# A four-layer attention kernel on one core: two narrow attentions share a subtraction between three engines, and one stage of projections gets another order on VectorE

## The chip, the core and the metric

The kernel runs on one core of a Trainium2 chip. The metric is the device time of one execution in microseconds (us). Five engines take part: TensorE (PE, with its weight load PEld beside it), VectorE (DVE), ScalarE (ACT), GpSimd (POOL) and SyncE (SP, which issues DMAs). Each works through its own queue in order; the queues are tied by semaphores only.

## The reference, cut to what matters

64 sequences of 64 tokens, 128 features each, pass through four layers, each a cross-attention and a feed-forward part. The change touches two places that have the same attention inside, with 16 heads of 8 features: the cross-attention of layer 2 and the causal latent attention in the feed-forward part of layer 2.

```python
# layer 2, cross-attention (y is the context)
q = (x @ wq + bq).reshape(B, SQ, 16, 8)
k = (y @ wk + bk).reshape(B, SKV, 16, 8)
v = (y @ wv + bv).reshape(B, SKV, 16, 8)
scores = einsum('bqhd,bkhd->bhqk', q, k) / sqrt(8)
out = einsum('bhqk,bkhd->bqhd', softmax(scores), v) @ wo + bo
# layer 2, latent attention on rmsnorm(x)
kv_lat, q_lat = xn @ W_kvd, xn @ W_qd
k, q, v = kv_lat @ W_ku, q_lat @ W_qu, kv_lat @ W_vu
q_rope, k_rope = q_lat @ W_ropeq, xn @ W_ropek     # times cos, plus the half-turned times sin
scores = einsum('bqhd,bkhd->bhqk', [q, q_rope], [k, k_rope]) / sqrt(8)   # causal
x = x + einsum('bhqk,bkhd->bqhd', softmax(scores), v) @ W_o
```

## The kernel before, in words

The 4096 tokens are 32 tiles of 128 tokens (two sequences each), and 8 quads of four tiles. The whole program is one chain of stages with a barrier of all engines between two of them. Four stages matter here.

**Narrow attention** (`narrow_attention`, from L2510; tensors `l2xa_*` for the cross-attention, `mlaa_*` for the latent one) goes over the 32 tiles. PE makes the scores of a tile in four PSUM banks `S` (L2565), one bank for a group of four heads; the latent one adds its causal mask with 16 small matmuls ahead (L2559). There is one `S`, so the scores of the next tile wait until DVE has read the last (`shifted`). DVE takes the maximum of each row and head (L2641, all four banks), subtracts it (L2644, all four banks, into `prob` in SBUF); ACT takes the exponential in place (L2616). PE turns the 128x1024 probabilities in eight transposes into two banks `T` (L2574), ACT copies them to `probT` in one copy of 1024 columns (L2627), PE weighs the values in 32 matmuls (L2585), DVE divides by the sums (L2653, L2656), PE turns the heads (L2592), ACT copies them (L2621), PE projects (L2596), DVE adds to the residual and takes statistics (L2663, L2665). POOL spreads the keys for the scores two tiles ahead (L2683).

The order on each engine is written out by hand. For tile t: PE does turn(t), scores(t+2), turn_heads(t-1), weigh(t), project(t-1). ACT does the copy to `probT` of t, exp(t+1), the copy of the heads of t-1. DVE does maximum and subtraction of t+2, then divides t, then updates t-1. `prob` and the spread keys have two buffers, `S`, `T`, `probT` and the bank of the weighed values one.

**Latent projections** (the first block of `latent_attention`, L2849) go over the 8 quads. For quad n, PE does four matmul pairs for queries and keys (L2941 to L2945; each f32 matmul of 512 columns shows as two), then four transposes of the normalised input of quad n+2 (L1262), then the values in 32 small matmuls (L2953). DVE does the products with cos and sin for q and k (L3046, L3049), then `turn_quad(n+2)`, the normalised input that the transposes of quad n+2 need (four operations, L3021), then the masked copies of the values (L2507). POOL adds the sin part to q and k (L2929, L2932). ACT copies the transposes (L1272) and makes a second normalised input `y` (L2995).

Of the kernel before, what the change touches and what calls it, by code (L numbers as in the profile page):

```python
# [13 lines left out]
ALU = mybir.AluOpType  # L14
# [10 lines left out]
H = 16  # L25
# [2484 lines left out]
def narrow_attention(k, tag, nw, wo, mask, load_next, residual=None):  # L2510
# [4 lines left out]
    with ExitStack() as ctx:  # L2515
# [20 lines left out]
        weighed, share_ready, heads_ready = sem("weighed"), sem("share_ready"), sem("heads_ready")  # L2536
        heads_turned, headsT_ready = sem("heads_turned"), sem("headsT_ready")
        projected, updated, stats_done = sem("projected"), sem("updated"), sem("stats_done")
        block = ctx.enter_context(nc.Block())
        AHEAD = 2  # L2540

        @block.sync
        def _(sp):
# [2 lines left out]
        @block.tensor  # L2546
        def _(pe):
            def scores(u):
                pe.wait_ge(keys_ready, u + 1)
                after(pe, shifted, u)  # L2550
                if mask is not None:
                    unit, bias = mask
                    for c in range(2):
                        first = c * GROUP
                        for g in range(4):
                            rows = slice(g * GROUP, (g + 1) * GROUP)
                            for b in range(2):
# [12 lines left out]
            def turn(t):  # L2570
                pe.wait_ge(exp_ready, t + 1)
                after(pe, probT_ready, t)
                for p in range(H // 2):
                    last = pe.transpose(T[:, p // 4, (p % 4) * P:(p % 4 + 1) * P],  # L2574
                                        prob[t % 2][:, 2 * p:2 * p + 2, :].rearrange("p h k -> p (h k)"),
                                        k.ident[:, :])
                last.then_inc(turned, 1)

            def weigh(t):
                pe.wait_ge(probT_ready, t + 1)  # L2580
                after(pe, heads_ready, t)
                for p in range(H // 2):
                    for b in range(2):
                        rows = slice(b * SEQ, (b + 1) * SEQ)
                        last = pe.matmul(O[rows, p * PAIR:(p + 1) * PAIR], probT[:, p, rows],  # L2585
                                         nw.v[:, 2 * t + b, p * PAIR:(p + 1) * PAIR], start=True, stop=True)
                last.then_inc(weighed, 1)
# [24 lines left out]
        @block.scalar  # L2612
        def _(act):
            def exp(u):
                act.wait_ge(shifted, u + 1)
                act.activation(prob[u % 2][:, :, :], prob[u % 2][:, :, :], ACT.Exp, scale=scale).then_inc(  # L2616
                    exp_ready, 1)

            def copy_headsT(t):
                act.wait_ge(heads_turned, t + 1)  # L2620
                act.copy(headsT[:, :], turned_heads).then_inc(headsT_ready, 1)  # L2621

            exp(0)
            for t in range(TILES):
                act.wait_ge(turned, t + 1)
                after(act, weighed, t)
                act.copy(probT[:, :, :], T[:, :, :].rearrange("p a (c q) -> p (a c) q", q=P)).then_inc(  # L2627
                    probT_ready, 1)
                if t + 1 < TILES:
                    exp(t + 1)  # L2630
                if t >= 1:
                    copy_headsT(t - 1)
            copy_headsT(TILES - 1)

        @block.vector
        def _(dve):
            def softmax(u):
                scores = S.rearrange("p g (h k) -> p g h k", k=SEQ)
                tops = top[u % 2][:, :].rearrange("p (g h) -> p g h", h=GROUP_HEADS)
                dve.wait_ge(scored, u + 1)  # L2640
                dve.tensor_reduce(tops, scores, AX.X, ALU.max).then_inc(top_ready, 1)  # L2641
                after(dve, turned, u - 1)
                dve.wait_ge(top_ready, u + 1)
                dve.tensor_tensor(prob[u % 2][:, :, :].rearrange("p (g h) k -> p g h k", h=GROUP_HEADS), scores,  # L2644
                                  tops.rearrange("p g (h a) -> p g h a", a=1).to_broadcast(
                                      [P, H // GROUP_HEADS, GROUP_HEADS, SEQ]),
                                  ALU.subtract).then_inc(shifted, 1)

            def divide(t):
                dve.wait_ge(weighed, t + 1)  # L2650
# [25 lines left out]

        @block.gpsimd
        def _(pool):
            for u in range(TILES):
                after(pool, scored, u - 1)  # L2680
                kt = nw.k[:, u * P:(u + 1) * P].rearrange("p (a n) -> p a n", a=1).to_broadcast(
                    [P, GROUP_HEADS, P])
                pool.tensor_tensor(keys[u % 2][:, :, :], kt, spread(nw.own[:, :], P), ALU.mult).then_inc(  # L2683
                    keys_ready, 1)


def attention2_weights(k):
# [161 lines left out]
def latent_attention(k, y, load_next):  # L2849
    nc = k.nc  # L2850
    _, _, w = ffn2_weights(k)
    with ExitStack() as outer:
# [4 lines left out]
        with ExitStack() as ctx:  # L2857
# [141 lines left out]
            def _(dve):  # L2999
# [39 lines left out]

                for n in range(QUADS):  # L3040
                    cols = slice(n * QUAD, (n + 1) * QUAD)
                    for bank, out, tmp, done, c_sem, s_sem, ready in (
                            (k.ps[1], nw.q, turned_q, q_done, q_cos, q_sin, q_ready),
                            (k.ps[2], nw.k, turned_k, k_done, k_cos, k_sin, k_ready)):
                        dve.wait_ge(done, n + 1)
                        dve.tensor_tensor(items(out[:, cols]), items(bank[:, 0, :]), table(cos),  # L3046
                                          ALU.mult).then_inc(c_sem, 1)
                        after(dve, ready, n)
                        dve.tensor_tensor(items(tmp[:, :]), items(bank[:, 1, :]), table(sin),  # L3049
                                          ALU.mult).then_inc(s_sem, 1)  # L3050
                    if n + 2 < QUADS:
                        turn_quad(n + 2)
                    for j in range(2):
                        dve.wait_ge(v_done, 2 * n + j + 1)
                        nw.values_vector(dve, 2 * n + j, k.ps[0][:, j, :]).then_inc(v_ready, 1)
# [228 lines left out]
```

## Time and profile before

| | us |
|---|---|
| median of 3 runs (1788.03 to 1788.54) | 1788.09 |
| the profiled execution itself | 1789.07 |
| its span, first to last instruction | 1787.2 |
| layer 2 cross-attention, first maximum to last update | 769.0 to 895.2 |
| latent projections, first projection to the end of the last | 903.3 to 985.7 |
| latent attention, first maximum to last update | 988.1 to 1114.6 |

The span is divided on the profile's page into 40 equal slices; the stages above lie in slices 18 to 25. "Busy" of an engine is the time in which it executes; idle time is put down to the instruction that released it, or to "issue" where the profile shows nothing that was waited for. The granted clock (PEclk) is 1.00 where TensorE was let run at 2.4 GHz and 0.50 where at 1.2 GHz; a mean over a stretch lies between.

### The profile page before, as it was taken

The page shows a single profiled execution, that of the slowest core. Times are in us where ns is not written, and L with a number is a line of the kernel's source. Part 1 is how long each engine was busy: PE and PEld are TensorE (multiplying, and loading weights), DVE is VectorE, ACT ScalarE, POOL GpSimd, SP SyncE. Part 2 cuts the span into 40 slices and gives each one's busy share as a digit, 9 for nine tenths or more (in the row PEclk, how much of TensorE's full clock was granted, in tenths as well). Part 3 has the DMA queues.
Part 4 walks back from the last instruction along what each step waited for, and adds up shares of the span by engine and source line. Part 5 has one row for each costly group of instructions (what it writes and reads, how often), then busy time and mean ns, then how long its engine had stood idle before and what let it go on. Part 6 is the DMA issues. An engine that isn't in the chain of part 4 may idle for free. (4 is left out here: it accounts for less than half of the span.)

```text
span 1787.2 us, 48561 instructions
## 1 busy us (share of the span) xinstructions
PE 1548.4 (87%) x19649; PEld 1200.3 (67%) x19654; DVE 1167.6 (65%) x2630; ACT 811.6 (45%) x1421; POOL 389.8 (22%) x410
## 2 busy tenths in 40 slices
PE   4799999979858459989867898799988999999877
PEld 4577778753337249757644676588876788887776
DVE  3456666665777782569845798677745666777553
ACT  3344444445464634346522455322244454555544
POOL 1122222210013220223132321000002223243354
PEclk9899999999959759989978899899999999999999
DMA  9950000010000000010000100000020000000344
GB/s 220 273 132 2 2 3 2 2 26 0 1 14 1 1 7 0 2 41 2 2 5 1 44 3 2 1 1 0 0 60 2 3 2 15 2 14 15 88 145 120
DMA packets 83312, 56.24 MB, mean 31 GB/s; under 512 B 16305, under 2 KB 76052, under 8 KB 83108
## 3 DMA queue, kind: packets, MB, share of 16 engines
q1 hardware_dynamic: 80836, 49.05, 11.5%
q0 software_dynamic: 2272, 4.27, 0.7%
q8 instruction: 152, 2.49, 0.6%
q14 instruction: 52, 0.43, 0.1%
HBM read 31.20 MB, written 22.56 MB: 30 GB/s over the span
## 5 line engine op out<-in xcount | busy, mean ns | idle before, releaser
L870 PE MATMUL bank<-ctxT,even 96*128 96x256 f32 x512 | 126.6, 394 | 12.4 <-PEq L49 12.4
L1468 PE MATMUL bank<-l2f_xnT,odd 128*128 (+1 forms) x512 | 133.0, 383 | 0.6 <-DVEq L3099 0.6
L1185 POOL TENSOR_TENSOR l0x_prob<-l0x_prob,l0x_share 128x1024 f32<-128x1024 f32 x32 | 60.8, 1900 | 299.4 <-DVE l0x_share L1111 299.4
L887 PE MATMUL bank<-even,ctxT 96*64 96x512 f32 x512 | 124.0, 605 | 0.6 <-ACT l3x_q L1018 0.3
L1185 POOL TENSOR_TENSOR l3x_prob<-l3x_prob,l3x_share 128x1024 f32<-128x1024 f32 x32 | 60.8, 1900 | 249.1 <-DVE l3x_share L1111 249.1
L870 PEld LDWEIGHTS bank<-ctxT,even 96*128 96x128 f32 x512 | 96.4, 198 | 25.7 <-issue 12.7
L1495 ACT ACTIVATE l2f_silu<-bank 128x256 f32<-128x256 f32 x128 | 49.0, 383 | 128.8 <-PE bank L1468 128.8
L1468 PEld LDWEIGHTS bank<-l2f_xnT,odd 128*128 128x128 f32 x512 | 88.5, 193 | 7.6 <-DVEq L3099 0.8
L1483 PEld LDWEIGHTS bank<-odd,l2f_hidden 128*128 128x128 f32 x512 | 75.8, 193 | 19.5 <-DVE l2f_hidden L1514 12.1
L1483 PE MATMUL bank<-odd,l2f_hidden 128*128 128x128 f32 x512 | 80.5, 280 | 7.7 <-DVE l2f_hidden L1514 7.3
L1107 DVE TENSOR_REDUCE l0x_total<-l0x_prob 128x16 f32<-128x1024 f32 x32 | 39.0, 1220 | 71.0 <-ACT l0x_prob L1027 71.0
L1514 DVE TENSOR_TENSOR l2f_hidden<-l2f_silu,bank 128x256 f32<-128x256 f32 x128 | 53.7, 420 | 41.5 <-ACT l2f_silu L1495 40.1
L1535 DVE SCALAR_TENSOR_TENSOR x<-bank,l2f_weight,x 128x128 f32 (+1 forms) x256 | 77.9, 345 | 2.1 <-PE bank L1483 1.3
L1107 DVE TENSOR_REDUCE l3x_total<-l3x_prob 128x16 f32<-128x1024 f32 x32 | 38.9, 1216 | 46.2 <-ACT l3x_prob L1027 46.1
L1048 ACT COPY l0x_heads<-bank 128x512 f32<-128x512 f32 x32 | 18.8, 586 | 104.1 <-PE bank L939 104.1
L863 PE MATMUL bank<-l0x_xnT,even 128*128 128x256 f32 x256 | 63.0, 393 | 2.7 <-issue 2.1
L887 PEld LDWEIGHTS bank<-even,ctxT 96*64 96x64 f32 x512 | 30.8, 135 | 51.0 <-issue 18.7
L1048 ACT COPY l3x_heads<-bank 128x512 f32<-128x512 f32 x32 | 18.7, 585 | 102.1 <-PE bank L939 102.1
L948 PEld LDWEIGHTS bank<-even,l0x_heads 128*128 128x128 f32 x512 | 62.0, 192 | 3.3 <-ACT l0x_heads L1048 1.0
L948 PEld LDWEIGHTS bank<-even,l3x_heads 128*128 128x128 f32 x512 | 61.8, 192 | 3.0 <-issue 0.8
L948 PE MATMUL bank<-even,l0x_heads 128*128 128x128 f32 x512 | 62.7, 276 | 1.0 <-DVE l0x_heads L1140 0.9
L948 PE MATMUL bank<-even,l3x_heads 128*128 128x128 f32 x512 | 62.7, 276 | 0.7 <-DVE l3x_heads L1140 0.5
(468 smaller groups left out, 3956.8 us busy)
## 6 DMA issues: line engine op xcount, KB each, us to landing
expert_rows<-blank SPq DMA_DIRECT2D x8, 2178.0 KB, 21.5
l3x_q<-in_L_ffn_W SPq DMA_DIRECT2D x39, 256.0 KB
odd<-in_L_ffn_w SPq DMA_DIRECT2D x2, 1408.0 KB, 9.4
l3x_keys<-expert_rows SPq DMA_DIRECT2D x39, 66.0 KB, 2.6
odd<-in_L_ffn_W SPq DMA_DIRECT2D x10, 256.0 KB, 4.3
x<-in_x SPq DMA_DIRECT2D x4, 512.0 KB, 8.4
spare<-in_ctx SPq DMA_DIRECT2D x1, 1536.0 KB, 12.5
even<-in_L_xattn_Wq SPq DMA_DIRECT2D x2, 512.0 KB
```

What stands on the lines that cost most here:

```text
L863: last = pe.matmul(ring[bank][:, e * GT:(e + 1) * GT], wq[:, p * P:(p + 1) * P], a.xnT[g % 2][:, :], start=True, stop=True)
L870: last = pe.matmul(ring[bank][:, e * GT:(e + 1) * GT], wk[:, p * P:(p + 1) * P], k.ctxT[0:C, g * GT:(g + 1) * GT], start=True, stop=True)
L887: last = pe.matmul(ring[b][r * SEQ:(r + 1) * SEQ, :], k.ctxT[0:C, at:at + SEQ], w[:, :, r, :], start=True, stop=True)
L948: last = pe.matmul(a.out, a.heads[:, c // 4, c % 4, :], wo[:, c, :], start=c == 0, stop=c == PAIRS - 1)
L1048: act.copy(a.heads[:, 0, :, :], a.A[:, 0, :].rearrange("p (c q) -> p c q", q=P)).then_inc(a.even_ready, 1)
L1107: dve.tensor_reduce(a.total[u % 2][:, :], a.prob[u % 3][:, :, :], AX.X, ALU.add).then_inc(a.total_ready, 1)
L1185: pool.tensor_tensor(a.prob[u % 3][:, :, :], a.prob[u % 3][:, :, :], spread(a.share[u % 2][:, :], SEQ), ALU.mult).then_inc(a.prob_ready, 1)
L1468: last = pe.matmul(out, self.up[:, e, c * P:(c + 1) * P], moving, start=True, stop=True)
L1483: last = pe.matmul(out, self.hidden[par][:, c, j * P:(j + 1) * P], self.down[:, e, c, :], start=c == 0, stop=c == self.chunks - 1)
L1495: act.activation(self.silu[par][:, :], banks[:, 0, 0:GT], ACT.Silu).then_inc(self.silu_ready, 1)
L1514: dve.tensor_tensor(self.hidden[par][:, 0, :], self.silu[par][:, :], k.ps[par][:, 1, 0:GT], ALU.mult).then_inc(self.hidden_ready, 1)
L1535: last = dve.scalar_tensor_tensor(xt, k.ps[2][:, par, j * D:(j + 1) * D], w, xt, ALU.mult, ALU.add)
```

## The change

In the narrow attentions DVE subtracts in three of the four banks only. ACT copies the fourth group's raw scores (256 columns) from PSUM to `prob` (`copy_last`), and POOL subtracts the maxima there in place (`shift_last`). Two semaphores come with it; `scores`, `exp` and the maximum each wait for one more. The turned probabilities are handed over in two halves: PE signals after four transposes and after eight, ACT makes two copies of 512 columns, PE weighs in two halves. In the latent projections `turn_quad(n+2)` stands ahead of the cos and sin products of quad n on DVE, and not behind them.

```diff
@@ narrow_attention, PE
             def scores(u):
                 pe.wait_ge(keys_ready, u + 1)
                 after(pe, shifted, u)
+                after(pe, last_copied, u)
...
             def turn(t):
                 pe.wait_ge(exp_ready, t + 1)
-                after(pe, probT_ready, t)
-                for p in range(H // 2):
-                    last = pe.transpose(...)
-                last.then_inc(turned, 1)
+                for a in range(2):
+                    after(pe, probT_ready, 2 * t - 1 + a)
+                    for p in range(4 * a, 4 * a + 4):
+                        last = pe.transpose(...)
+                    last.then_inc(turned, 1)
 
             def weigh(t):
-                pe.wait_ge(probT_ready, t + 1)
                 after(pe, heads_ready, t)
-                for p in range(H // 2):
...
+                for a in range(2):
+                    pe.wait_ge(probT_ready, 2 * t + a + 1)
+                    for p in range(4 * a, 4 * a + 4):
...
+                    last.then_inc(weighed, 1)
@@ ACT
             def exp(u):
                 act.wait_ge(shifted, u + 1)
+                act.wait_ge(last_shifted, u + 1)
...
+            def copy_last(u):
+                act.wait_ge(top_ready, u + 1)
+                after(act, turned, 2 * (u - 1))
+                act.copy(prob[u % 2][:, last_heads, :].rearrange("p h k -> p (h k)"), S[:, LAST, :]).then_inc(
+                    last_copied, 1)
+            copy_last(0)
             exp(0)
+            copy_last(1)
             for t in range(TILES):
-                act.wait_ge(turned, t + 1)
-                after(act, weighed, t)
-                act.copy(probT[:, :, :], ...).then_inc(probT_ready, 1)
+                for a in range(2):
+                    act.wait_ge(turned, 2 * t + a + 1)
+                    after(act, weighed, 2 * t - 1 + a)
+                    act.copy(probT[:, 4 * a:4 * a + 4, :], ...).then_inc(probT_ready, 1)
                 if t + 1 < TILES:
                     exp(t + 1)
                 if t >= 1:
                     copy_headsT(t - 1)
+                if t + AHEAD < TILES:
+                    copy_last(t + AHEAD)
@@ DVE
                 dve.wait_ge(scored, u + 1)
+                after(dve, last_shifted, u - 1)
                 dve.tensor_reduce(tops, scores, AX.X, ALU.max).then_inc(top_ready, 1)
...
-                dve.tensor_tensor(prob (four groups), scores, tops, ALU.subtract)
+                dve.tensor_tensor(prob (groups 0:LAST), scores[:, 0:LAST], tops[:, 0:LAST], ALU.subtract)
@@ POOL
+            def shift_last(u):
+                pool.wait_ge(top_ready, u + 1)
+                pool.wait_ge(last_copied, u + 1)
+                last = prob[u % 2][:, last_heads, :]
+                pool.tensor_tensor(last, last, spread(top[u % 2][:, last_heads], SEQ), ALU.subtract).then_inc(
+                    last_shifted, 1)
+            for u in range(AHEAD):
+                spread_keys(u)
+            for u in range(TILES):
+                if u + AHEAD < TILES:
+                    spread_keys(u + AHEAD)
+                shift_last(u)
@@ latent_attention, DVE
                 for n in range(QUADS):
                     cols = slice(n * QUAD, (n + 1) * QUAD)
+                    if n + 2 < QUADS:
+                        turn_quad(n + 2)
                     for bank, ... in (q, k):
...
-                    if n + 2 < QUADS:
-                        turn_quad(n + 2)
                     for j in range(2):
                         dve.wait_ge(v_done, 2 * n + j + 1)
```

## Rows read from the trace of the kernel before

**Rows 1.** The page, part 1: busy time, share of the span, instructions.
```profile
PE 1548.4 (87%) x19649; PEld 1200.3 (67%) x19654; DVE 1167.6 (65%) x2630; ACT 811.6 (45%) x1421; POOL 389.8 (22%) x410
```
**Rows 2.** Busy time by stretch: length, each engine (instructions), granted clock, DMA share, GB/s.
```profile
961.61:973.32 11.71, 8.36 (x46) 5.44 (x45) 5.93 (x10) 3.50 (x9) 2.56 (x2) 0.76 0.00 0
973.32:979.38 6.06, 6.06 (x43) 3.42 (x41) 3.78 (x6) 1.79 (x5) 1.70 (x2) 0.91 0.01 3
```
**Rows 3.** Timeline of the latent projections: start, length, engine, line, idle before.
```profile
907.38 0.19 PEld L2945 LDWEIGHTS bank<-mla_xnT,mla_kx_rot 128*128 128x128 f32 x1 [0.24 <-issue]
...
946.53 0.42 PEld L1262 LDWEIGHTS bank<-ident,mla_xn 128*128 128x128 f32 x4 [4.18 <-DVE mla_xn L3021]
...
947.12 3.28 PEld L2953 LDWEIGHTS bank<-mla_full,mla_xnT 128*64 128x64 f32 x32 [0.17 <-issue]
...
976.53 0.19 PEld L2945 LDWEIGHTS bank<-mla_xnT,mla_kx_rot 128*128 128x128 f32 x1 [0.24 <-issue]
...
977.48 1.73 PEld L2953 LDWEIGHTS bank<-mla_full,mla_xnT 128*64 128x64 f32 x32 [0.76 <-issue]
...
983.00 1.73 PEld L2953 LDWEIGHTS bank<-mla_full,mla_xnT 128*64 128x64 f32 x32 [0.76 <-issue]
```
**Rows 4.** The normalising operations of the projections: shortest, median and longest in ns.
```profile
L3021 DVE TENSOR_SCALAR mla_xn<-x,mean,mla_both x32: 333/339/1289, 900.2 to 968.3; 128x128 f32<-128x128 f32 x32
```
**Rows 5.** Busy time by stretch: the two attentions at full clock, 27 and 26 tiles.
```profile
787.14:883.40 96.26, 91.20 (x1594) 68.06 (x1593) 90.78 (x163) 57.09 (x82) 27.02 (x26) 1.00 0.01 2
...
1008.73:1103.30 94.57, 88.46 (x1951) 69.07 (x1950) 88.26 (x157) 55.30 (x79) 25.99 (x25) 1.00 0.01 3
```
**Rows 6.** Timeline of one tile's period in the cross-attention, some rows of it.
```profile
881.19 1.23 DVE L2644 TENSOR_TENSOR l2xa_prob<-bank,l2xa_top 128x1024 f32<-128x1024 f32 x1
...
881.48 0.91 PEld L2574 LDWEIGHTS bank<-ident,l2xa_prob 128*128 128x128 f32 x8
...
882.56 0.24 PEld L2565 LDWEIGHTS bank<-l2xa_keys,odd 32*64 32x64 f32 x16 [0.17 <-issue]
...
882.66 1.01 ACT L2627 COPY l2xa_probT<-bank 128x1024 f32<-128x1024 f32 x1 [1.45 <-PE bank L2574]
...
883.21 0.14 PEld L2592 LDWEIGHTS bank<-ident,l2xa_heads 128*128 128x128 f32 x1 [0.42 <-DVE l2xa_heads L2656]
...
883.35 1.23 DVE L2641 TENSOR_REDUCE l2xa_top<-bank 128x16 f32<-128x1024 f32 x1
883.57 1.06 ACT L2616 ACTIVATE l2xa_prob<-l2xa_prob 128x1024 f32<-128x1024 f32 x1
...
883.73 1.11 PE L2585 MATMUL bank<-l2x_v_all,l2xa_probT 128*64 128x18 f32 x32 [0.18 <-ACT l2xa_probT L2627]
884.53 0.26 ACT L2621 COPY l2xa_headsT<-bank 128x128 f32<-128x128 f32 x1
884.68 1.23 DVE L2644 TENSOR_TENSOR l2xa_prob<-bank,l2xa_top 128x1024 f32<-128x1024 f32 x1
884.84 0.30 PEld L2596 LDWEIGHTS bank<-even,l2xa_headsT 128*128 128x128 f32 x2
...
885.06 0.91 PEld L2574 LDWEIGHTS bank<-ident,l2xa_prob 128*128 128x128 f32 x8
...
886.24 1.01 ACT L2627 COPY l2xa_probT<-bank 128x1024 f32<-128x1024 f32 x1 [1.45 <-PE bank L2574]
```
**Rows 7.** Timeline of the latent attention: from one subtraction to the next maximum.
```profile
1042.66 1.23 DVE L2644 TENSOR_TENSOR mlaa_prob<-bank,mlaa_top 128x1024 f32<-128x1024 f32 x1
...
1044.00 0.19 PEld L2559 LDWEIGHTS bank<-mla_causal,mla_unit 32*64 32x64 bf16 x16 [0.43 <-issue]
...
1044.95 1.23 DVE L2641 TENSOR_REDUCE mlaa_top<-bank 128x16 f32<-128x1024 f32 x1
```
**Rows 8.** Prices of a 512-column ACT copy (the page) and of POOL's key spreading.
```profile
L1048 ACT COPY l0x_heads<-bank 128x512 f32<-128x512 f32 x32 | 18.8, 586 | 104.1 <-PE bank L939 104.1
...
L2683 POOL TENSOR_TENSOR l2xa_keys<-l2x_k_all,l2x_own x32: 1038/1039/1041, 767.1 to 876.4; 128x512 f32<-128x512 f32 x32
```

More of the change, by code:

```diff
@@ L2538, in narrow_attention @@
         projected, updated, stats_done = sem("projected"), sem("updated"), sem("stats_done")
+        last_copied, last_shifted = sem("last_group_copied"), sem("last_group_shifted")
         block = ctx.enter_context(nc.Block())
         AHEAD = 2
+        LAST = H // GROUP_HEADS - 1
+        last_heads = slice(LAST * GROUP_HEADS, H)
         @block.sync
@@ L2571, in turn @@
                 pe.wait_ge(exp_ready, t + 1)
-                after(pe, probT_ready, t)
-                for p in range(H // 2):
-                    last = pe.transpose(T[:, p // 4, (p % 4) * P:(p % 4 + 1) * P],
-                                        prob[t % 2][:, 2 * p:2 * p + 2, :].rearrange("p h k -> p (h k)"),
-                                        k.ident[:, :])
-                last.then_inc(turned, 1)
+                for a in range(2):
+                    after(pe, probT_ready, 2 * t - 1 + a)
+                    for p in range(4 * a, 4 * a + 4):
+                        last = pe.transpose(T[:, a, (p % 4) * P:(p % 4 + 1) * P],
+                                            prob[t % 2][:, 2 * p:2 * p + 2, :].rearrange("p h k -> p (h k)"),
+                                            k.ident[:, :])
+                    last.then_inc(turned, 1)
             def weigh(t):
-                pe.wait_ge(probT_ready, t + 1)
                 after(pe, heads_ready, t)
-                for p in range(H // 2):
[L2583 to L2587, printed above, removed]
+                for a in range(2):
+                    pe.wait_ge(probT_ready, 2 * t + a + 1)
+                    for p in range(4 * a, 4 * a + 4):
+                        for b in range(2):
+                            rows = slice(b * SEQ, (b + 1) * SEQ)
+                            last = pe.matmul(O[rows, p * PAIR:(p + 1) * PAIR], probT[:, p, rows],
+                                             nw.v[:, 2 * t + b, p * PAIR:(p + 1) * PAIR], start=True, stop=True)
+                    last.then_inc(weighed, 1)
             def turn_heads(t):
@@ L2621, in copy_headsT @@
                 act.copy(headsT[:, :], turned_heads).then_inc(headsT_ready, 1)
+            def copy_last(u):
[4 more added lines that the diff above has]
+            copy_last(0)
             exp(0)
+            copy_last(1)
             for t in range(TILES):
-                act.wait_ge(turned, t + 1)
-                after(act, weighed, t)
-                act.copy(probT[:, :, :], T[:, :, :].rearrange("p a (c q) -> p (a c) q", q=P)).then_inc(
-                    probT_ready, 1)
+                for a in range(2):
+                    act.wait_ge(turned, 2 * t + a + 1)
+                    after(act, weighed, 2 * t - 1 + a)
+                    act.copy(probT[:, 4 * a:4 * a + 4, :], T[:, a, :].rearrange("p (c q) -> p c q", q=P)).then_inc(
+                        probT_ready, 1)
                 if t + 1 < TILES:
@@ L2640, in softmax @@
                 dve.wait_ge(scored, u + 1)
+                after(dve, last_shifted, u - 1)
                 dve.tensor_reduce(tops, scores, AX.X, ALU.max).then_inc(top_ready, 1)
-                after(dve, turned, u - 1)
+                after(dve, turned, 2 * (u - 1))
                 dve.wait_ge(top_ready, u + 1)
-                dve.tensor_tensor(prob[u % 2][:, :, :].rearrange("p (g h) k -> p g h k", h=GROUP_HEADS), scores,
-                                  tops.rearrange("p g (h a) -> p g h a", a=1).to_broadcast(
-                                      [P, H // GROUP_HEADS, GROUP_HEADS, SEQ]),
+                dve.tensor_tensor(prob[u % 2][:, :, :].rearrange("p (g h) k -> p g h k", h=GROUP_HEADS)[:, 0:LAST],
+                                  scores[:, 0:LAST],
+                                  tops[:, 0:LAST, :].rearrange("p g (h a) -> p g h a", a=1).to_broadcast(
+                                      [P, LAST, GROUP_HEADS, SEQ]),
                                   ALU.subtract).then_inc(shifted, 1)
             def divide(t):
-                dve.wait_ge(weighed, t + 1)
+                dve.wait_ge(weighed, 2 * t + 2)
                 o = O[:, 0:VCOLS].rearrange("p (c n) -> p c n", n=PAIR)
@@ L2678, in _, with spread_keys @@
         def _(pool):
-            for u in range(TILES):
+            def spread_keys(u):
                 after(pool, scored, u - 1)
```

## The prediction, on record before the changed kernel ran

> **What bounds the kernel now.** I read the page first: PE is busy for 87% of the span, DVE for 65% [rows 1]. That is a mean over many stages, and the change touches three of them, so I went on to busy time by stretch, to the waits of the projections, and then to the timeline of one period of each loop.
>
> In the latent projections the bound is a wait. The window of quad 5 is 11.71 us long with PE busy for 8.36 and a granted clock of 0.76 (its neighbours are alike); quad 6, which has no quad n+2 to normalise, takes 6.06 us with PE busy throughout [rows 2]. The timeline says why: ahead of the transposes (L1262) PE's loader is idle for 4.18 us and is released by DVE's L3021 [rows 3]. This row stands there six times, for quads 0 to 5, always with 4.18. DVE makes quad n+2's input only after the sin product of k, which needs the last of PE's own projections: PE waits for work that DVE could have done while PE was projecting. What follows the gap runs slowly too: the loads of the 32 value matmuls last 3.28 us behind it, and 1.73 us in quads 6 and 7 where no gap precedes [rows 3]. That is TensorE at 1.2 GHz against 2.4 GHz.
>
> In the attentions PE and DVE are both busy for 93 to 95% of the stretch at full clock. The period is 96.26 / 27 = 3.57 us in the cross-attention and 94.57 / 26 = 3.64 us in the latent one [rows 5]. Several loops lie close together:
> - ACT with PE [rows 6]: copy of the turned probabilities 882.66, exp 883.57 (0.91 later), copy of the heads 884.53 (0.96), projection 884.84 (0.31), transposes 885.06 (0.22), next copy 886.24 (1.18): 3.58 us. This one binds in the cross-attention.
> - DVE [rows 6]: from one subtraction to the next 3.49 us, of which 1.33 lie between maximum and subtraction. Its work nearly fills the period.
> - the single score buffer: subtraction 1042.66, mask and scores from 1044.00 (0.11 behind its end), maximum 1044.95 [rows 7], and then the 1.33 us to the next subtraction: 2.29 + 1.33 = 3.62 us. This one binds in the latent attention.
> - PE alone [rows 6]: 1.08 + 0.65 + 0.52 + 1.11 + 0.22 = 3.58, of which at least 0.18 (the matmul row) and at most 0.38 (about that lies between the load and the copy it waits for) is a wait for ACT's copy. So 3.2 to 3.4 us if nothing waits. The mask lengthens it by about 0.1 in the latent attention, an estimate from its 0.19 us of loads [rows 7], partly beside other work.
>
> **The projections, step by step.** Nothing is added or taken away; four DVE operations per quad are moved ahead of four others. No DMA and no queue of SP moves with them. In the new place they come behind the value copies of quad n-1. DVE then has some 1.1 us of work (four at 0.34, overlapping) before the cos product of q, whose input comes about 2 us after PE starts on the quad: hidden. Beside POOL one of the four lasts 1289 ns in place of 339 [rows 4]; POOL's addition for k ends before the new place, except in quad 0, where POOL is filling constants. Even 2 us there end before PE wants the input. DVE's load per quad is 5.9 us with the slow one [rows 2], some 4.9 without, and PE's turns out to be 6.1, so PE becomes the bound, narrowly.
>
> PE's new period: projections to values 983.00 - 979.38 = 3.62 us (the window boundary in [rows 2] is the start of quad 7), transposes 947.12 - 946.53 = 0.59, values 979.38 - 977.48 = 1.90 [rows 3]. Sum 6.11 us. Quad 0's projections still start at the low clock and end loading at 907.38; behind them 0.95 (977.48 - 976.53) to the transposes, 0.59, 1.90: quad 1 starts at 910.82. Five periods of 6.11 bring quad 6 to 941.37, where it was 973.32 before: 31.95 us. Quad 6 itself then finds the high clock: 3.62 + 1.90 = 5.52 in place of 6.06, 0.54 more. Together **32.5 us**. Bounds: if only the gap of 4.18 shrinks to the 0.76 of the gapless quads, and the clock gives nothing, 6 x 3.42 = 20.5 us; above, 33.5 if every gap between loads goes as well as in quad 7.
>
> On the clock, the row comes first: the six gaps precede six slow value blocks, and the two quads without gap are at 0.91 and above. The Trainium skill says the same of kernels that wait inside every pass (TensorE: Matmul & The Clock Gate, section "HAM oscillation — how this bites in real kernels"): PE is throttled again in each wait and each block starts cold. By that rule the whole 32.5 follows; without it the lower bound of 20.5.
>
> **The attentions, step by step.** Removed: a quarter of the subtraction. The maximum and the subtraction of 1024 columns take 1.23 us each; at DVE's rate a quarter is 256 columns, some 0.27 us by the slope (1.23 - 0.26 for 1024 - 128 columns gives 0.28; I take 0.27). DVE's loop becomes 3.49 - 0.27 = 3.22, the score loop in the latent attention 3.62 - 0.27 = 3.35.
>
> ACT gets one 256-column copy and splits one in two. A copy costs 0.26 for 128 columns [rows 6], 0.586 for 512 [rows 8], 1.01 for 1024 [rows 6]; so 256 cost about 0.37, and the two halves 1.17 for 1.01. Started back to back, each overlaps the next by 0.1. ACT's load goes from 2.33 to 2.86 us a tile: it fits. Its loop with PE: halves 0.97, exp 0.96, heads 0.31, projection 0.22, and the first half-copy can start four transposes earlier (a load pitch of 0.91 / 8 = 0.11 each), so 1.18 - 0.44 = 0.74: 3.20 us. The copy of the fourth group falls between the heads and the next half-copy, where about 1.0 us is free; it waits for the maximum, which at a period of 3.3 ends about 0.2 us after the heads' copy, so it ends some 0.4 us before the next half is wanted. The subtraction on POOL costs between 0.47 and 0.65 us (half of L2683's 1.04 [rows 8] is 0.52); I take 0.55. POOL's load is 1.6 us a tile; the result is there about 0.6 us before exp wants it. Queued behind ACT's new wait are the copies of the next tile, and for them PE's weighing; behind POOL's, only the keys of two tiles later.
>
> PE gains nothing and gets three more waits a tile. No row prices a wait that is already met; it lies between 0 and about 0.1 us. So PE alone sets the new period: about 3.30 from its bounds, plus 0.05 for the waits, 3.35 in the cross-attention; 0.1 more, 3.45, in the latent one, just above its score loop. Gains: 27 x (3.57 - 3.35) = 5.9 us and 26 x (3.64 - 3.45) = 4.9 us. The last tile of each attention has its chain in the open and gains the four transposes, 0.4 each: 0.8. The first four tiles run at the low clock, bound by PE: nothing. Together **11.6 us**; bounds 0 (PE's waits at 0.1 each and its upper value) or a loss of 2, and 17.8 (27 x 0.35 + 26 x 0.29 + 0.8) if DVE and the score buffer bind at 3.22 and 3.35.
>
> Sum: 32.5 + 11.6 = 44.1 us. The profiled execution took 1789.07 us (span 1787.2 and 1.87 around it), so 1745.0; the median of the runs is 0.98 lower, which gives **1744.0 us**.
>
> **The rivals.**
> - *A, the forecast:* PE bounds all three stages. 1744, its own range 1738 to 1751.
> - *B, the attentions stand still:* PE's added waits, or ACT's copy that waits for the maximum ahead of the half-copies, eat the quarter. For it: four loops lie within 0.4 us, and the one without any gain is PE's. Then only the projections count: 1788.09 - 32.5 = 1755.6.
> - *C, PE has more air than I read:* the attentions fall to 3.22 and 3.35. For it: in both, the loader shows idle time; against it, the matmuls nearly none. 1788.09 - 32.5 - 17.8 = 1737.8.
> - *D, the projections keep their low clock or find another wait* (DVE at 5.9 us, a normalising operation blocked beside POOL in every quad): 20.5 us there and 11.6 in the attentions: 1756, or 1768 with B.
> - *E, slower:* POOL's new subtraction stops DVE, as its addition stopped L3021 for 1289 - 339 = 950 ns [rows 4]. With one such stop on each of 64 tiles 61 us are lost: 1744 + 61 + 11.6 (the attentions' gain gone) = 1817. It decides from 44 / 64 = 0.7 us a tile. Against it: the maximum lasts 1.23 us [rows 6] although POOL's key spreading starts beside it on each tile. The Trainium skill (SBUF — State Buffer, section "SBUF: two separate sides") also speaks against it: only DVE operations in a two-port mode, or with two SBUF inputs, lose the shared port to POOL, and DVE's here read PSUM with at most one SBUF operand.
>
> **How the numbers follow.** A 0.52, B 0.17, C 0.13, D 0.15, E 0.03. The likeliest gives 1744.0. From C's 1737.8 with a little beyond to B's and D's 1756 with their spread, 1736 to 1759 leaves out half of C's far side, the D with B, and E: under 2 in 10. No change within 0.2% (3.6 us, what a measurement of this kernel tells from none) would need a loss of 29 us in the attentions against the projections' gain: 0.02. Slower: E, 0.02 of its 0.03. Faster 0.96.
>
> **What would show it.** In the changed profile: no idle time of some 4 us ahead of the transposes of a quad; quads 1 to 5 at 6.1 us and a granted clock near 1.00; all normalising operations of quads 3 and up near 340 ns; about 32 us less between the first projection and the first scores of the latent attention. In the attentions: subtraction near 0.96 us, a 256-column ACT copy near 0.37, POOL's near 0.55, periods near 3.35 and 3.45 with PE's matmuls without idle time. I am wrong if quads stay above 8 us, if the attentions' periods stay at 3.57 and 3.64, or if DVE's operations beside POOL grow.

## The result and the profile after

The changed kernel took 1730.76 us (median of 4 executions, 1726.67 to 1737.80) against 1788.20 of the kernel before: ratio 0.9683, 95% interval 0.9644 to 0.9721. That is 57.4 us less. Forecast were 44.1 us less, 1744.0, with a range of 1736 to 1759: the direction held, the size did not, and the time lies outside the range, below it. The profiled execution took 1726.77 us with a span of 1724.9.

The page of the changed kernel, part 1 (as in [rows 1]):

```profile
PE 1520.6 (88%) x19649; PEld 1184.4 (69%) x19654; DVE 1143.7 (66%) x2630; ACT 840.4 (49%) x1549; POOL 428.9 (25%) x474
```

ACT and POOL have 128 and 64 more instructions (per tile: one copy more by the split, one for the fourth group; one subtraction). PE's count is the same, and it is busy for 28 us less. Half of that goes with the clock: from the first projection of quad 0 to that of quad 6 PE is busy for 36.4 us where it was 49.9, at a granted clock of 0.98 where it was 0.79. But 5.3 us fall in the two stretches of [rows 5], where the clock was 1.00 before too (91.20 and 88.46 us busy became 87.51 and 86.82 by as many matmuls): there the matmul rows of before held some waiting. Busy time by stretch, to be held against [rows 2, 5]; the first two stretches are 27 tiles of the cross-attention and 26 of the latent one, the third is quad 3 of the projections:

```profile
781.48:869.07 87.59, 87.51 (x1594) 67.92 (x1593) 82.84 (x163) 69.11 (x136) 43.58 (x53) 1.00 0.01 3
955.52:1042.34 86.82, 86.82 (x1951) 68.46 (x1950) 81.30 (x156) 66.52 (x131) 41.90 (x51) 1.00 0.01 3
...
905.06:911.03 5.97, 5.97 (x47) 3.67 (x45) 4.98 (x10) 2.23 (x7) 2.56 (x3) 1.00 0.01 3
```

The periods are 87.59 / 27 = 3.24 us and 86.82 / 26 = 3.34 us, where they were 3.57 and 3.64. The quad takes 5.97 us, where it took 11.7. In all three PE is busy for the whole stretch, at the high clock. DVE stays at 94 to 95% of the attentions (82.84 of 87.59, 81.30 of 86.82): it does 0.29 us less per tile, and the period is shorter by about as much.

The timeline of quad 3 of the projections (start, length, engine, line), against [rows 3]:

```profile
905.79 1.10 DVE L3055 TENSOR_SCALAR mla_xn<-x,mean,mla_both 128x128 f32<-128x128 f32 x4
...
907.09 0.69 DVE L3082 TENSOR_TENSOR odd<-bank,mla_cos 128x512 f32<-128x512 f32 x1 [0.19 <-PE bank L2976]
...
908.17 0.14 PEld L1262 LDWEIGHTS bank<-ident,mla_xn 128*128 128x128 f32 x1 [0.24 <-issue]
...
909.13 1.73 PEld L2987 LDWEIGHTS bank<-mla_full,mla_xnT 128*64 128x64 f32 x32 [0.17 <-issue]
```

The four normalising operations (now L3055) take 1.10 us together and end at 906.89; PE's first load of them is at 908.17: the idle time of 4.18 ahead of the transposes is 0.24 of issue. DVE waits 0.19 for the cos product's input, so the step does not hold DVE up. The values' loads take 1.73 in place of 3.28. The normalising operations over the whole stage (shortest, median, longest in ns), against [rows 4]:

```profile
L3055 DVE TENSOR_SCALAR mla_xn<-x,mean,mla_both x32: 336/341/2119, 883.4 to 918.5; 128x128 f32<-128x128 f32 x32
```

The longest is now 2119 ns. It belongs to the four of quad 0, while POOL fills constants; the prediction allowed 2 us for them, and they take 3.98:

```profile
885.71 4.12 POOL L2500 MEMSET mla_v_all<- 64x512 f32 x4 [3.38 <-DVE mla_xn L3055]
886.00 3.98 DVE L3055 TENSOR_SCALAR mla_xn<-x,mean,mla_both 128x128 f32<-128x128 f32 x4
...
890.28 0.14 PEld L1262 LDWEIGHTS bank<-ident,mla_xn 128*128 128x128 f32 x1 [0.24 <-DVE mla_xn L3055]
```

They end at 889.98, 0.30 us ahead of PE's load, which comes 0.43 after the one before it (889.85), as in the other quads. So it costs PE nothing, but not by much.

The timeline of one period of the cross-attention, against [rows 6]; L2660 is the maximum, L2663 DVE's subtraction, L2633 ACT's copy of the fourth group, L2710 POOL's subtraction, L2643 the half-copies:

```profile
867.18 0.96 DVE L2663 TENSOR_TENSOR l2xa_prob<-bank,l2xa_top 128x768 f32<-128x768 f32 x1
867.19 0.91 PEld L2579 LDWEIGHTS bank<-ident,l2xa_prob 128*128 128x128 f32 x8
...
867.94 1.07 ACT L2643 COPY l2xa_probT<-bank 128x512 f32<-128x512 f32 x2 [0.46 <-PE bank L2579]
...
868.27 0.23 PEld L2569 LDWEIGHTS bank<-l2xa_keys,odd 32*64 32x64 f32 x16 [0.17 <-issue]
...
868.90 1.07 ACT L2623 ACTIVATE l2xa_prob<-l2xa_prob 128x1024 f32<-128x1024 f32 x1
868.93 0.14 PEld L2598 LDWEIGHTS bank<-ident,l2xa_heads 128*128 128x128 f32 x1 [0.43 <-DVE l2xa_heads L2676]
...
869.07 1.23 DVE L2660 TENSOR_REDUCE l2xa_top<-bank 128x16 f32<-128x1024 f32 x1
869.19 1.01 PEld L2591 LDWEIGHTS bank<-l2x_v_all,l2xa_probT 128*64 128x64 f32 x32
...
870.23 0.30 PEld L2602 LDWEIGHTS bank<-even,l2xa_headsT 128*128 128x128 f32 x2
...
870.32 0.38 ACT L2633 COPY l2xa_prob<-bank 128x256 f32<-128x256 f32 x1 [0.20 <-DVE l2xa_top L2660]
...
870.45 0.91 PEld L2579 LDWEIGHTS bank<-ident,l2xa_prob 128*128 128x128 f32 x8
...
870.84 0.61 POOL L2710 TENSOR_TENSOR l2xa_prob<-l2xa_prob,l2xa_top 128x256 f32<-128x256 f32 x1 [2.61 <-ACT l2xa_prob L2633]
...
871.20 1.07 ACT L2643 COPY l2xa_probT<-bank 128x512 f32<-128x512 f32 x2 [0.50 <-PE bank L2579]
```

PE's steps are 1.08 + 0.66 + 0.26 + 1.04 + 0.22 = 3.26 us, and no wait for ACT's copy is left among them. The first half-copy starts 0.75 us after the transposes' start, the whole copy did 1.18 after. The subtraction takes 0.96, the copy of the fourth group 0.37 to 0.38, POOL's subtraction 0.61.

Two profiled executions are not enough for a balance of the whole: this one is already 4.1 us ahead where the first changed stage begins (first maximum at 764.8 against 769.0), in stages that the change does not touch. So I split the change on the chip.

### The profile page after: what moved, and what is told of

Its sections match the earlier page's. It is cut to its first block and busy times, and to the rows that moved or that the text cites. A ratio compares the mean times of both kernels' runs of the same rounds, so it can differ in the third digit from the quotient of the medians.

```text
span 1724.9 us, 49063 instructions
## 1 busy us (share of the span) xinstructions
PE 1520.6 (88%) x19649; PEld 1184.4 (69%) x19654; DVE 1143.7 (66%) x2630; ACT 840.4 (49%) x1549; POOL 428.9 (25%) x474
## 5 line engine op out<-in xcount | busy, mean ns | idle before, releaser
L1185 POOL TENSOR_TENSOR l0x_prob<-l0x_prob,l0x_share 128x1024 f32<-128x1024 f32 x32 | 60.9, 1904 | 298.6 <-DVE l0x_share L1111 298.6
L887 PEld LDWEIGHTS bank<-even,ctxT 96*64 96x64 f32 x512 | 30.8, 135 | 50.8 <-issue 18.4
## 6 DMA issues: line engine op xcount, KB each, us to landing
expert_rows<-blank SPq DMA_DIRECT2D x8, 2178.0 KB, 21.4
```

Source lines behind the costliest of these rows:

```text
L887: last = pe.matmul(ring[b][r * SEQ:(r + 1) * SEQ, :], k.ctxT[0:C, at:at + SEQ], w[:, :, r, :], start=True, stop=True)
L1185: pool.tensor_tensor(a.prob[u % 3][:, :, :], a.prob[u % 3][:, :, :], spread(a.share[u % 2][:, :], SEQ), ALU.mult).then_inc(a.prob_ready, 1)
```

## The experiments

Each is told against the runs of the kernel before on the same chip; there that kernel's own median lay between 1784.9 and 1791.9, so only figures of one chip are subtracted. "Step" is the time from one maximum (L2641 before, L2660 after) to the next, "period" the mean of the last 26 steps.

**Each stage alone.** e1 is the kernel before with only `turn_quad(n + 2)` moved; e2 the changed kernel with it put back.

> The kernel before with the new order in the latent projections alone. Theory (the wait for the normalised input and the low clock behind it go): the stretch from the first projection to the first maximum of the latent attention is some 34 us shorter, as in the changed kernel (84.8 us before, 50.6 after from first transposes to first maximum), the quads at 5.97 us; total about 1754. Rival (part of that gain belongs to the attention behind it, or to clock luck of the single profiled execution): under 30 us.

> The changed kernel with the projections in their old order. Theory: the two attentions alone give 24 us (12.5 and 11.5 between stage marks in the traces), total about 1764, periods 3.25 and 3.33 us. Rival (the forecast's own figure, PE alone bounds them at 3.35 and 3.45, and the rest of the profiled gain is chance upstream): 11 to 12 us, total about 1776.

e1: 1751.19 us against 1784.9, ratio 0.9798 (0.9770 to 0.9826), 33.7 us less. e2: 1762.58 us, ratio 0.9857 (0.9823 to 0.9891), 22.3 us less. By their ratios the gains are 36 and 25.5 us. The sum of the medians' gains, 56.0, lies near the whole change's 57.4: nothing here shows that the stages help or hinder each other. Busy time of one quad in e1:

```profile
905.27:911.24 5.97, 5.97 (x47) 3.67 (x45) 4.99 (x11) 2.22 (x5) 2.54 (x3) 1.00 0.01 3
```

5.97 us, PE full, as in the changed kernel. From the first projection to the latent attention's first maximum e1 takes 52.0 us against 84.8 (the two figures in its expectation, 84.8 and 50.6, also run from the first projection). In e2 the periods are 3.24 and 3.34. So the attentions gave 22 us (the interval of the ratio spans 19.5 to 31.6) and not the 11.6 of the forecast: e2's rival, the forecast's own figure, falls.

**Each half of the attention's change alone**, projections in the old order. e3 has the split hand-over, e4 the fourth group on ACT and POOL:

```diff
 e3, ACT (PE's turn and weigh are split alike)
-                act.wait_ge(turned, t + 1)
-                act.copy(probT[:, :, :], ...)
+                for a in range(2):
+                    act.wait_ge(turned, 2 * t + a + 1)
+                    act.copy(probT[:, 4 * a:4 * a + 4, :], ...)
 e4, the changed attention with
-                for a in range(2):
-                    act.wait_ge(turned, 2 * t + a + 1)
-                    act.copy(probT[:, 4 * a:4 * a + 4, :], ...)
+                act.wait_ge(turned, t + 1)
+                act.copy(probT[:, :, :], ...)
```

> The kernel before with the turned probabilities handed over in halves alone. Theory (two loops lie one behind the other, ACT with PE at 3.58 and DVE or the score buffer at 3.49 and 3.62): the halves open only the first, so the cross-attention goes from 3.57 to about 3.49, the latent one stays near 3.62; total gain 3 to 5 us. Rival (the halves are what the gain comes from, the quarter on POOL is idle work): 12 us or more, periods near 3.3.

> The kernel before with the fourth group copied by ACT and shifted by POOL alone, probabilities copied whole. Theory (this opens the DVE and the score loops, but ACT with PE stays at 3.58): cross-attention stays at 3.57, latent one goes from 3.64 to 3.58; total gain 0 to 3 us, so that the two halves of the change together give far more (24) than the sum of each alone (3 to 8). Rival (DVE is the bound and the quarter alone pays): 12 to 17 us, periods near 3.3.

| | cross-attention | latent attention | total against before | ratio (95%) |
|---|---|---|---|---|
| before | 3.57 | 3.64 | | |
| e3, halves | 3.51 (median step 3.48) | 3.64 (median 3.62) | -4.0 | 0.9971 (0.9956 to 0.9986) |
| e4, fourth group | 3.57 | 3.57 | -7.0 | 0.9963 (0.9943 to 0.9984) |
| e2, both | 3.24 | 3.34 | -22.3 | 0.9857 (0.9823 to 0.9891) |

The two parts give 4.0 and 7.0 alone (by their ratios, 5.2 and 6.6) and 22.3 together. The loops of the prediction explain the periods to 0.02 us: with halves alone DVE's 3.49 and the score buffer's 3.62 are left, with the fourth group alone ACT with PE's 3.58 in both. e4's 7.0 is more than the 0 to 3 expected, and its periods give only 1.6 us of it, all in the latent attention. In its profile the rest lies at the starts: five steps take 18.4 and 18.5 us against 21.7 and 20.6. How much of that is the clock's (below) is open. DVE in e3, two subtractions of the cross-attention:

```profile
833.58 1.23 DVE L2647 TENSOR_TENSOR l2xa_prob<-bank,l2xa_top 128x1024 f32<-128x1024 f32 x1
835.74 1.22 DVE L2644 TENSOR_REDUCE l2xa_top<-bank 128x16 f32<-128x1024 f32 x1
837.06 1.22 DVE L2647 TENSOR_TENSOR l2xa_prob<-bank,l2xa_top 128x1024 f32<-128x1024 f32 x1
```

3.48 apart, where the loop said 3.49. ACT and PE in e4, same attention:

```profile
862.36 1.01 ACT L2640 COPY l2xa_probT<-bank 128x1024 f32<-128x1024 f32 x1 [1.18 <-PE bank L2578]
...
863.27 1.06 ACT L2621 ACTIVATE l2xa_prob<-l2xa_prob 128x1024 f32<-128x1024 f32 x1
...
864.23 0.26 ACT L2626 COPY l2xa_headsT<-bank 128x128 f32<-128x128 f32 x1
...
864.54 0.30 PEld L2600 LDWEIGHTS bank<-even,l2xa_headsT 128*128 128x128 f32 x2
...
864.76 0.91 PEld L2578 LDWEIGHTS bank<-ident,l2xa_prob 128*128 128x128 f32 x8
...
865.94 1.01 ACT L2640 COPY l2xa_probT<-bank 128x1024 f32<-128x1024 f32 x1 [1.18 <-PE bank L2578]
```

0.91, 0.96, 0.31, 0.22 and 1.18: the steps of [rows 6] unchanged, 3.58 us, while DVE now waits 0.28 us for scores in each tile.

**The clock's share in the projections.** e6 is the kernel before; the wait stays, PE works in it.

```diff
                     keys_and_queries(n)
                     if n + 2 < QUADS:
+                        for _ in range(4):
+                            pe.matmul((k.r6, k.r7)[n % 2][:, :], k.ident[:, :],
+                                      tr.xnT[:, n * QUAD:(n + 1) * QUAD], start=True, stop=True)
                         tr.tensor(pe, n + 2)
```

> The kernel before; in quads 0 to 5 of the latent projections PE makes four further f32 matmuls of 512 columns (their result is not used) while it waits for the normalised input. The wait stays, its reason too; only the idle time before it is filled. Theory (a third of the projections' gain is clock: values 1.73 us in place of 3.28): quads go from 11.7 to 9.5 to 10 us, 9 to 13 us less in all, granted clock near 1.00. Rival (the clock gives nothing, the whole gain is the wait): quads stay at 11.7 us or grow, since four matmuls of 0.86 us nearly fill the 4.18.

1780.56 us against 1791.93, ratio 0.9937 (0.9920 to 0.9953): 11.4 us less by work that nobody uses. One quad by busy time, and PE's timeline in it:

```profile
941.87:951.41 9.54, 9.54 (x54) 5.10 (x52) 5.93 (x10) 2.22 (x7) 2.57 (x2) 1.00 0.00 0
```
```profile
945.41 3.60 PE L2974 MATMUL bank<-mla_xnT,ident 128*128 128x512 f32 x8
948.93 0.66 PE L1262 MATMUL bank<-ident,mla_xn 128*128 128x128 f32 x4
949.52 1.97 PE L2953 MATMUL bank<-mla_full,mla_xnT 128*64 128x128 f32 x32
```

The quad takes 9.54 us at a clock of 1.00, where it took 11.7 at 0.76. The 1.97 us of value matmuls behind it are those of the quads without a gap (1.97 at 977.48 and 983.00 in the kernel before). So of the 33.7 us about 12 are the clock (11.4 in total, 11.9 from the first projection to the first maximum), and 21 to 22 are the wait itself (6 x (9.54 - 5.97) = 21.4). What in PE's idleness the clock follows is not shown; the run shows that with the gap filled it stays at 2.4 GHz.

**What bounds the attentions now.** After e2 my theory was that DVE (3.22 by the prediction's own sum) binds the cross-attention and PE the latent one. e7 leaves DVE's statistics of tiles 2 to 31 out of both attentions, e8 the sixteen mask matmuls of each tile of the latent one, and e11 puts one matmul more on PE. Each ran once, and only its periods are used:

```diff
 e7, DVE
+                if t < 2:
                     dve.wait_ge(updated, t + 1)
                     dve.bn_stats(k.stats[:, t, :], base[:, t, :])
 e8
-        narrow_attention(k, "mlaa", nw, w["o"], (unit[:, :, :], causal[:, :, :, :]), load_next, residual=y)
+        narrow_attention(k, "mlaa", nw, w["o"], None, load_next, residual=y)
 e11, PE, in weigh(t)
                 after(pe, heads_ready, t)
+                pe.matmul(O[:, 3 * P:4 * P], k.ident[:, :], k.ident[:, :], start=True, stop=True)
```

> The changed kernel without DVE's statistics of tiles 2 to 31 in both attentions (0.29 us a tile; the norms behind them use old statistics). Theory (in the changed kernel DVE binds the cross-attention and PE the latent one): the period of the first falls from 3.25 to PE's own, 3.15 to 3.22; that of the second stays at 3.33. Rival A (DVE binds both): both fall by 0.1 or more. Rival B (ACT with PE binds both): neither moves.

> The changed kernel without the sixteen mask matmuls of each tile of the latent attention (its scores are then not causal). Theory (PE binds the latent attention): its period falls from 3.33 to the cross-attention's 3.25. Rival (DVE or ACT binds it): it stays at 3.33.

> The changed kernel with one further f32 matmul of 128 columns on PE in each tile of both attentions, into free columns of the bank of the weighed values, ahead of the weighing (result not used). Theory (PE alone bounds both attentions): both periods grow by what such a matmul takes of PE, 0.2 us as the projection's 0.22 between its load and the next, to about 3.45 and 3.54 us. Rival (ACT with PE, or the single score buffer, binds; PE only looks full because matmuls are pipelined): it sits in air, the periods grow by under 0.1.

| | cross-attention | latent attention |
|---|---|---|
| changed kernel | 3.24 | 3.34 |
| e7, 0.29 us less on DVE | 3.24 | 3.34 |
| e8, no mask matmuls | 3.24 | 3.24 |
| e11, one matmul more | 3.44 | 3.55 |

e7 fells my theory for the cross-attention: DVE's 0.29 us are worth nothing. What came is what its rival B said, ACT with PE; e11 tells that rival from PE alone. The stretch of e7 (length, then PE, PEld, DVE):

```profile
800.00:850.00 50.00, 49.92 (x921) 39.07 (x921) 43.75 (x77) 39.61 (x78) 25.79 (x31) 1.00 0.01 3
```

DVE fell to 88% and PE stayed full. e8 takes 0.10 us off the latent attention and makes it equal to the other; e11 adds 0.20 to the one and 0.21 to the other. The loads around the added matmul, in one tile of e11:

```profile
853.94 0.14 PEld L2599 LDWEIGHTS bank<-ident,l2xa_heads 128*128 128x128 f32 x1 [0.39 <-issue]
853.94 0.36 PEld L2586 LDWEIGHTS bank<-ident 128*128 128x128 f32 x2
...
854.42 1.01 PEld L2592 LDWEIGHTS bank<-l2x_v_all,l2xa_probT 128*64 128x64 f32 x32
```

From the heads to the weighing it is 0.48 where it was 0.26 (868.93 to 869.19 in the changed kernel): the price of one matmul is 0.22, and 0.20 of it arrive in the period. The loop of ACT with PE does not pass through this matmul, nor does that of the score buffer; had one of them set the period, the matmul would have cost less. PE alone bounds both attentions of the changed kernel. e7 does not say how far behind DVE and ACT stand; by the prediction's sums their loops (3.22 and 3.20) are just under PE's 3.24.

**The unaltered changed kernel again, and a version that starts with a warm PE.** e5 and e12 repeat it; e10 and e13 add three matmuls at each attention's start, where PE would be idle:

```diff
+            def busy(n):
+                for _ in range(n):
+                    pe.matmul(T[:, 0, :], k.ident[:, :], nw.q[:, 0:QUAD], start=True, stop=True)
+
+            busy(1)
             for u in range(AHEAD):
                 scores(u)
+                busy(1)
```

> The changed kernel unaltered, once more, beside the runs of before on the same chip. Theory (the attentions' gain is 22 to 24 us, that of the projections 34; what lies beyond in the first profile, 4 us ahead of any changed stage, is chance): total 54 to 58 us less than before, and in this profile the periods 3.25 and 3.33 us again while the start of the first changed stage moves by some us. Rival (the executions differ because the changed stages lose the high clock in some of them): the stages' own lengths differ by 5 us or more between the two profiles.

> The changed kernel; at the start of both attentions PE makes three further f32 matmuls of 512 columns (result not used), one ahead of the first scores and one behind each of the first two, where it would sit idle for 2 to 2.5 us each time. Theory (what differs between executions, and what the first tiles lose, is the low clock at each attention's start: tiles of 4.8 and 5.8 us against 3.2): the high clock comes one to three tiles sooner, first to sixth maximum 2 to 5 us shorter in each attention, total 3 to 9 us under the changed kernel's 1731. Rival (the clock comes when it comes; the fillers only delay the scores): same or up to 3 us slower.

> The changed kernel, unaltered, on the same chip as the next. Theory: total near 1731; in the profile both periods 3.25 and 3.33 us; the length of the first tiles of the cross-attention (five steps of the maximum) somewhere between 18 us (high clock from the third tile) and 23 us (low clock for five).

> The changed kernel with the three further matmuls at the start of each attention, on the same chip as the last. Theory: five steps of the maximum take 16.7 and 16.8 us, as in its first profile, in place of 18 to 23 and 18.3; total 2.5 to 6 us under the run beside it. Rival (its first total was luck of the chip): within 1.5 us of the run beside it.

e5: 1730.99 against 1791.93, ratio 0.9662 (0.9646 to 0.9679); e12: 1735.40 against 1786.32, ratio 0.9707 (0.9685 to 0.9729). The gains of the changed kernel in three sessions are thus 57.4, 60.9 and 50.9 us; e5's is above the 54 to 58 expected. The periods are the same in every profile (3.24 and 3.34); what moves is the start of the attentions. The cross-attention's first five steps took 19.9 us in the first profile, 18.0 in e5 and 24.7 in e12 (outside its expected 18 to 23), at granted clocks of 0.66, 0.76 and 0.52. In e12 this stretch of five steps, and the one behind it, read:

```profile
766.64:791.30 24.66, 20.66 (x215) 14.91 (x215) 13.43 (x21) 12.64 (x21) 8.36 (x11) 0.52 0.28 71
791.30:875.61 84.31, 84.22 (x1535) 65.39 (x1534) 79.81 (x157) 65.95 (x131) 41.92 (x51) 1.00 0.01 3
```

and in e13, with the three matmuls:

```profile
766.35:783.00 16.65, 13.82 (x219) 9.07 (x219) 13.14 (x21) 11.62 (x21) 8.37 (x11) 1.00 0.42 106
783.00:867.17 84.17, 84.06 (x1535) 65.27 (x1534) 79.68 (x158) 66.45 (x131) 41.92 (x51) 1.00 0.01 3
```

Granted clock 0.52 against 1.00, 24.66 us against 16.65. The latent attention's five steps: 20.0 us at 0.67 against 16.8 at 1.00. e10: 1726.18 us against 1790.89, ratio to before 0.9652 (0.9633 to 0.9671). e13: 1726.16 us (1719.75 to 1729.21) beside 1735.40 (1731.60 to 1738.82) on the same chip, ratio to before 0.9654 (0.9627 to 0.9680). The ranges of e12 and e13 do not touch; the difference of 9.2 us is more than the 2.5 to 6 I expected. In the two profiles the starts differ by 11.2 us (8.0 and 3.2); how often the other executions had a slow start, no run shows. This version beats both kernels. e5's rival does not hold as a loss of the clock within the loops, since all periods agree; but it is right that the changed stages' own lengths differ between executions, by the clock at their start.

In the cross-attention the start of the kernel before is steadier: in the four profiles with DVE subtracting all four groups (before, e1, e3, e6) these five steps of the cross-attention took 21.7 to 21.8 us. The eight profiles with the fourth group on ACT and POOL and without the three matmuls (the changed kernel, e2, e4, e5, e7, e8, e11, e12) spread from 18.0 to 24.7, mean 21.3. The latent attention's start varies in the old kernel too: 20.6 us in the first profile and in e3, 18.6 in e1, 22.8 in e6.

## Why the prediction was wrong

Step by step:

- **The bound of the projections, and its removal**: held. Forecast 32.5 us, measured 33.7 (e1). The gap vanished, the four operations went back to 340 ns, PE bounds the quad. The term that missed is PE's quad, 6.11 forecast and 5.97 measured, by two errors that partly cancel. I took 0.95 us (976.53 to 977.48) between the last projection's load and the next group's from the quads that have no transposes; with transposes behind, the loader goes on after 0.43 (907.74 to 908.17). And the transposes, 0.59 us behind the gap, take 0.96 (908.17 to 909.13) in the new stream.
- **The clock behind the gap**: held as a share. Forecast bounds were 20.5 without it and 32.5 with it; e6 measured the clock's share alone at 11 to 12 us.
- **The cost of the added operations**: held. 0.96, 0.37 and 0.61 us were measured for 0.96, 0.37 and 0.55; ACT's new wait and POOL's new place do not show in PE's period. The stop of DVE beside POOL (rival E) does not appear: the subtraction takes 957 to 959 ns on all tiles, with POOL's subtraction beginning beside it.
- **PE alone in the attentions**: that PE would bind was right; the size of its terms failed. I put its period at 3.35 and 3.45, the profiles show 3.24 and 3.34. My bounds of 3.2 and 3.4 were two readings of one wait [rows 6]: the matmul row's 0.18 leaves 0.34 from heads to weighing, the loader's 0.38 leaves 0.14. The measured step is 0.26, between them, and the weighing behind it takes 1.04 where I had 1.11. I took the middle, 3.30, and added 0.05 for three more waits, a price that no row had. With these waits in it the period is 3.24, so they can cost at most 0.04 above my lower bound; no run takes them away alone, and their own price stays open. Steady tiles gave (96.26 - 87.59) + (94.57 - 86.82) = 16.4 us and not 10.8. That is close to rival C (3.22 and 3.35), to which I gave 0.13; its reason, more air on PE, is what e7, e8 and e11 show.
- **The ends of the attentions**: failed, mis-sized. I gave 0.4 us to each last tile. But the last two tiles have no scores of other tiles to make between their steps, and PE waited there for ACT's copy before (1.23 us in the row below); the halves shorten that on more than one tile. Weighing to weighing of the last two tiles of the cross-attention, before:

```profile
887.30 1.01 PEld L2585 LDWEIGHTS bank<-l2x_v_all,l2xa_probT 128*64 128x64 f32 x32 [0.46 <-ACT l2xa_probT L2627]
...
890.88 1.01 PEld L2585 LDWEIGHTS bank<-l2x_v_all,l2xa_probT 128*64 128x64 f32 x32 [1.23 <-ACT l2xa_probT L2627]
```

  and after:

```profile
872.41 1.01 PEld L2591 LDWEIGHTS bank<-l2x_v_all,l2xa_probT 128*64 128x64 f32 x32
...
875.12 1.04 PEld L2591 LDWEIGHTS bank<-l2x_v_all,l2xa_probT 128*64 128x64 f32 x32 [0.43 <-issue]
```

  3.58 us became 2.71. From the last maximum to the next stage's first transposes it was 17.99 us and is 15.54, in the latent attention 15.87 and 14.47: 3.85 us in all, where I had 0.8. e3, with the halves alone, has 16.0 and 15.1; e4 has 17.5 and 16.1: the halves do most of it. These ends differ with the clock too (the latent one takes 17.7 in e1, whose attention is the old one, at a granted clock of 0.67 in place of 0.85).
- **The starts of the attentions**: I wrote that the first tiles gain nothing, and had no term for a clock that differs by execution. Over their first five steps the cross-attention gained 1.8 us and the latent one 2.3 in the first profile; in e12 the cross-attention's took 24.7 us against 21.7 before.

The sum as it should have been: 33.7 + 16.4 + 3.85 = 54.0, and the measured 50.9 to 60.9 lie around it. Against the forecast, 5.6 us of the miss are the periods, 3.0 the ends and 1.2 the projections; the last 3.5 of the first session's 57.4 are in no term. The starts' 4.1 of the first profile would cover them, but they differ by execution. The lower end of the range, 1736, was C with little beyond; with the measured periods, the ends and 33.7 it would have had to reach 1734 before any spread. The four executions of before agreed within 0.5 us, and I took that for the changed kernel's spread too. But on the chip of e1 to e4 alone 19 executions of the kernel before went from 1781.9 to 1793.2, as wide as the changed kernel's 1726.7 to 1737.8, although its cross-attention starts alike in every profile. So the spread of the totals is not explained by the starts alone.

## What to carry to other kernels

Where several loops lie within a few per cent, write each down and change them together: here each part of the attentions' change alone was worth 4 to 7 us and both 22, because either left a loop standing at or near the old period. For an engine that will become the bound, read each of its steps with its own wait bracket taken off, loader and matmul both, and keep the range as wide as the two readings are apart. An order on one engine that makes PE wait can cost twice, as here: 21 us by the wait and 12 by the clock behind it.

## What the runs showed of the hardware

- At the start of a stage the granted clock can differ between executions: the changed kernel showed five steps in 18.0, 19.9 and 24.7 us at 0.76, 0.66 and 0.52, where the kernel before and its variants e1, e3 and e6 took 21.7 to 21.8. Three f32 matmuls of 512 columns in the idle stretches at that start gave 16.6 us in the cross-attention and 16.8 in the latent one in both profiles (e10, e13), and a median of 1726.2 us in both sessions; the executions still spread, from 1719.8 to 1732.2.
- Work without use can save time: four matmuls (3.60 us of PE) in each of its six waits made the kernel before 11.4 us faster (e6).
- A further f32 matmul of 128 columns cost 0.20 us of the period where PE is full (e11).
- The matmul row shows less idle time than there is to gain: before, it was idle for 5.06 us in 27 tiles of the cross-attention, and the same matmuls at the same clock of 1.00 then took 8.67 us less.
- A single normalising operation on DVE took 2119 ns beside POOL's filling of constants, where its kind takes 341; beside POOL's additions it had been 1289 [rows 4].
